# Second expert layer gathers its result rows by slot at the end instead of scattering them per block; weight loads move to a later chunk of the scan

## What was changed

In the second expert layer the per-block scatter goes. SP stores `ys` in slot order, as the first layer does; when all stores have landed, POOL fetches each token's two rows by slot, with 128 indirect DMAs of 128 rows (16 groups of 4 token tiles and 2 rows), and DVE adds them group by group. The three routing steps that made the scatter's targets become one that keeps the slots. In the scan, the loads of the attention's and the experts' weights are issued in chunk 14 instead of chunk 1, and the wait for the `b2` load moves from SP to DVE.

```diff
             def chunk(i, p):
                 if ahead(i, p) and not (isinstance(i, int) and i == 0 and p == 0):
                     load(*ahead(i, p))
-                load_res(i, p)
+                if not (isinstance(i, int) and i == NC // 2 - 1 and p == 1):
+                    load_res(i, p)
                 if behind(i, p):
                     store(*behind(i, p))
-                if isinstance(i, int) and i == 0 and p == 1:
+                if isinstance(i, int) and i == NC // 2 - 1 and p == 0:
+                    load_res(i, 1)
                     folding.loads(sp)
                     raw.loads(sp)
...
-        sp.wait_ge(b2_in, 16)
...
+        dve.wait_ge(b2_in, 16)
...
-            if by_slot:
-                quads(sp, keep_rows)
-                for k in range(AHEAD):
-                    sp.wait_ge(kept[k], 16 * (NB // AHEAD))
+            quads(sp, keep_rows)
+            for k in range(AHEAD):
+                sp.wait_ge(kept[k], 16 * (NB // AHEAD))
+            if dst is None:
                 return
-            for k in range(AHEAD):
-                sp.wait_ge(scattered[k], 32 * (NB // AHEAD))
-            for g in range(NG + AHEAD):
-                if g < NG:
-                    if g >= AHEAD:
-
-                        sp.wait_ge(added, g - AHEAD + 1)
-                    for k in range(2):
-                        sp.dma_start(yg[g % AHEAD][:, k, :, :], pickt[k, g]).then_inc(got[g % AHEAD], 16)
-                if g >= AHEAD:
-                    sp.wait_ge(added, g - AHEAD + 1)
-                    sp.dma_start(dstt[g - AHEAD], x_all[:, Q * (g - AHEAD):Q * (g - AHEAD + 1), :]).then_inc(stored, 16)
+            for g in range(NG):
+                sp.wait_ge(added, g + 1)
+                sp.dma_start(dstt[g], x_all[:, Q * g:Q * (g + 1), :]).then_inc(stored, 16)
             sp.wait_ge(stored, 16 * NG)
...
-            def put(j):
-                pool.wait_ge(ys_s, j + 1)
-                for r in range(BR):
-                    pool.indirect_dma_start(A["picked"], bass.IndirectOffsetOnAxis(
-                        ap=targeti[:, BR * j + r:BR * j + r + 1], axis=0),
-                        ys[j % AHEAD][:, r, :], None).then_inc(scattered[j % AHEAD], 16)
...
-            for j in range(NB + LAG):
-                if j + AHEAD < NB:
-
-                    pool.wait_ge(xT_ps, j + 1)
-                    fetch(j + AHEAD)
-                if j >= LAG and not by_slot:
-                    put(j - LAG)
+            for j in range(NB - AHEAD):
+
+                pool.wait_ge(xT_ps, j + 1)
+                fetch(j + AHEAD)
+            if dst is None:
+                return
+            pool.wait_ge(route, R["posi"])
+            for p in range(AHEAD):
+                pool.wait_ge(kept[p], 16 * (NB // AHEAD))
+            for g in range(NG):
+                if g >= AHEAD:
+                    pool.wait_ge(added, g - AHEAD + 1)
+                for k in range(2):
+                    for q in range(Q):
+                        t = Q * g + q
+                        pool.indirect_dma_start(yg[g % AHEAD][:, k, q, :], None, A["slots"], bass.IndirectOffsetOnAxis(
+                            ap=X.posi[:, k, t:t + 1], axis=0)).then_inc(X.got[g % AHEAD], 16)
...
-                    dve.wait_ge(kept[p] if by_slot else scattered[p], 16 * i if by_slot else 32 * i)
+                    dve.wait_ge(kept[p], 16 * i)
...
-            for g in range(0 if by_slot else NG):
-                dve.wait_ge(got[g % AHEAD], 32 * (g // AHEAD + 1))
+            for g in range(0 if dst is None else NG):
+                dve.wait_ge(X.got[g % AHEAD], 32 * Q * (g // AHEAD + 1))
```

More of the change, by code:

```diff
@@ L756 @@
 AHEAD = 4
-LAG = 3
 ROUND = 1.5 * 2.0 ** 23
@@ L771, in __init__ @@
         self.fetched = [sem(f"fetched{g}") for g in range(AHEAD)]
-        self.scattered = [sem(f"scattered{g}") for g in range(AHEAD)]
+        self.got = [sem(f"rows_got{g}") for g in range(AHEAD)]
         self.gathered = [sem(f"gathered{g}") for g in range(2)]
@@ L789, in __init__ @@
         self.row = sb("row", [P, 1])
-        self.spare = sb("spare", [P, NA])
 class RawExperts:
@@ L814, in setup_experts @@
     iot = sb("iot", [P, NB + CB + NX], mybir.dt.int32)
-    iot2 = sb("iot2", [P, P + NA + 2 * NT + 1 + NA], mybir.dt.int32)
+    iot2 = sb("iot2", [P, P + NA + 2 * NT + 1], mybir.dt.int32)
     small_in, b2_in, high, low, masked, iotas, copied, turned = (
@@ L851, in _ @@
                   channel_multiplier=1).then_inc(iotas, 1)
-        pool.iota(iot2[:, P + NA + 2 * NT + 1:], pattern=[[P, NA]], base=2 * B * T, channel_multiplier=1).then_inc(iotas, 1)
     @block.scalar
@@ L863, in _ @@
     def _(dve):
-        dve.wait_ge(iotas, 8)
+        dve.wait_ge(iotas, 7)
         nc.vector.tensor_copy(X.block_row[:, :], iot[:, 0:NB]).then_inc(copied, 1)
@@ L871, in _ @@
         nc.vector.tensor_copy(X.row[:, :], iot2[:, P + NA + 2 * NT:P + NA + 2 * NT + 1]).then_inc(copied, 1)
-        nc.vector.tensor_copy(X.spare[:, :], iot2[:, P + NA + 2 * NT + 1:]).then_inc(copied, 1)
         dve.wait_ge(turned, 1)
@@ L889, with ffn @@
          "sums_kept", "one", "inverse", "row0", "row1", "row", "held", "id0", "id", "id_held", "second", "token0", "token"]
-ROUTE_END = {False: ["empty", "spare", "target", "targeti"], True: ["posi"]}
-def ffn(nc, ctx, A, X, ident, bank, name, src, dst, by_slot, early=None):
+ROUTE.append("posi")
+def ffn(nc, ctx, A, X, ident, bank, name, src, dst=None, early=None):
     with ExitStack() as tmp:
@@ L927, in ffn @@
         found = sb("found", [P, 2, NA])
-        one, inverse, trow, held, tid, second, token, empty, target = (sb(n, [P, NA]) for n in (
-            "one", "inverse", "trow", "held", "tid", "second", "token", "empty", "target"))
-        tokeni, targeti = (sb(n, [P, NA], mybir.dt.int32) for n in ("tokeni", "targeti"))
+        one, inverse, trow, held, tid, second, token = (sb(n, [P, NA]) for n in (
+            "one", "inverse", "trow", "held", "tid", "second", "token"))
+        tokeni = sb("tokeni", [P, NA], mybir.dt.int32)
         blki = sb("blki", [P, NB], mybir.dt.int32)
@@ L936, in ffn @@
         ys = [sb(f"ys{p}", [P, BR, P]) for p in range(AHEAD)]
-        yg = [] if by_slot else [sb(f"yg{k}", [P, 2, Q, E]) for k in range(AHEAD)]
+        yg = [] if dst is None else [sb(f"yg{k}", [P, 2, Q, E]) for k in range(AHEAD)]
         (eps_set, aggr, rstd_s, xnr, xTp, xTr, logits, L_cp, route, ex_s, sums,
@@ L950, in ffn @@
         xn_kept = [sem(f"xn_kept{p}") for p in range(2)]
-        fetched, scattered, before = X.fetched, X.scattered, 32 * (NB // AHEAD) * X.calls
+        fetched, before = X.fetched, 32 * (NB // AHEAD) * X.calls
         X.calls += 1
         kept = [sem(f"kept{g}") for g in range(AHEAD)]
-        got = [sem(f"got{g}") for g in range(AHEAD)]
         stored = sem("stored")
-        dstt = None if by_slot else dst.rearrange("b t e -> (b t) e").rearrange("(g q p) e -> g p q e", q=Q, p=P)
+        dstt = None if dst is None else dst.rearrange("b t e -> (b t) e").rearrange("(g q p) e -> g p q e", q=Q, p=P)
         normt = A["normed"].rearrange("(g q p) e -> g p q e", q=Q, p=P)
-        pickt = A["picked"][0:2 * B * T, :].rearrange("(k g q p) e -> k g p q e", k=2, q=Q, p=P)
         slott = A["slots"].rearrange("(j r p) e -> j p r e", r=BR, p=P)
@@ L967, in ffn @@
         block = setup_experts(nc, ctx, sb, open_block, A, X, early, ident, bank) if early else open_block()
-        R = {n: k + 1 for k, n in enumerate(ROUTE + ROUTE_END[by_slot])}
+        R = {n: k + 1 for k, n in enumerate(ROUTE)}
         def pairs(eng, count, step):
@@ L1081, in _ @@
                 fetch(j)
-            if not by_slot:
-                pool.wait_ge(route, R["targeti"])
-            for j in range(NB + LAG):
-                if j + AHEAD < NB:
-                    pool.wait_ge(xT_ps, j + 1)
-                    fetch(j + AHEAD)
-                if j >= LAG and not by_slot:
-                    put(j - LAG)
+            for j in range(NB - AHEAD):
[14 more added lines that the diff above has]
+                            ap=X.posi[:, k, t:t + 1], axis=0)).then_inc(X.got[g % AHEAD], 16)
         @block.tensor
@@ L1416, in _ @@
             did("token", v.tensor_copy(tokeni[:, :], token[:, :]))
[L1417 to L1423, removed]
+            did("posi", v.tensor_copy(X.posi[:, :, :], pos[:, :, :]))
             regs = expert_registers(dve)
@@ L2276, in build @@
             experts = Experts(sb, sem)
-            ffn(nc, ctx, A, experts, ident, bank, "ffn1", A["x1"], None, True, raw)
+            ffn(nc, ctx, A, experts, ident, bank, "ffn1", A["x1"], early=raw)
         attention(nc, ctx, A, heads, experts, ident, bank, A["x1"], A["x2"], A["x3"])
-        ffn(nc, ctx, A, experts, ident, bank, "ffn2", A["x3"], A["out"], False)
+        ffn(nc, ctx, A, experts, ident, bank, "ffn2", A["x3"], A["out"])
 INPUTS = dict(x="L0_attn_a_x", Wq="L0_attn_a_Wq", Wk="L0_attn_a_Wk", Wv="L0_attn_a_Wv", Walpha="L0_attn_a_Walpha",
```

(1 more changed line is left out.)

## What the kernel has to compute

```python
def _L0_ffn_ref(x, Wg, W1, b1, W2, b2):
    xs = x.reshape(-1, x.shape[-1])                       # 8192 tokens x 128
    weights, sel = jax.lax.top_k(xs @ Wg, 2)              # 2 of 8 experts
    weights = jax.nn.softmax(weights, axis=1)
    h = jax.nn.relu(jnp.einsum('td,edf->etf', xs, W1) + b1[:, None, :])   # 512 wide
    out_e = jnp.einsum('etf,efd->etd', h, W2) + b2[:, None, :]
    picked = out_e[sel, tok[:, None]]
    return jnp.einsum('tk,tkd->td', weights, picked)
x = x + scan(layernorm(x)); x = x + ffn(layernorm(x)); x = x + attention(layernorm(x)); x = x + ffn(layernorm(x))
```

## Where the time went without the edit

| | |
|---|---|
| time before, median of 3 runs | 2573.34 us (2571.94 to 2579.3) |
| the profiled execution: its own time, its span | 2566.48 us, 2564.7 us |
| busy share PE / DVE / ACT / POOL | 69% / 75% / 56% / 54% |
| blocks of the first expert layer, 913 to 1151 us: PE, DVE, POOL busy; granted clock | 219.09, 186.96, 121.49 us of 238; 1.00 |
| blocks of the second expert layer, 2086 to 2515 us: the same | 312.34, 177.58, 283.17 us of 429; 0.77 |

### Its profile

How to read it: one execution, slowest core, us unless ns; L and a number is a source line. 1 busy time by engine, 2 the same in 40 slices (tenths; PEclk the granted TensorE clock), 3 DMA queues, 4 the chain that set the end, 5 groups by cost and what they waited for, 6 DMA issues and landing times. The chain is left out here.

```text
span 2564.7 us, 59433 instructions
## 1 busy us (share of the span) xinstructions
PE 1759.5 (69%) x16780; PEld 1409.3 (55%) x16781; DVE 1918.4 (75%) x4981; ACT 1444.0 (56%) x3722; POOL 1386.8 (54%) x1511
## 2 busy tenths in 40 slices
PE   4556666666645589983888888888866467777671
PEld 2334444444434278871777777777766245555561
DVE  7689899999977867774898988898957943444346
ACT  5466676666632267761777777787762233443341
POOL 3445454445510055533788888888860056666661
PEclk8678777777765599995999999999985567777776
DMA  1200000000031023331121212211114011111117
GB/s 26 75 21 18 21 17 21 15 23 18 17 100 48 5 70 78 77 67 35 47 54 47 52 49 52 52 51 52 46 33 119 0 36 43 41 42 42 42 40 208
DMA packets 186755, 122.01 MB, mean 48 GB/s; under 512 B 23936, under 2 KB 175392, under 8 KB 186528
## 3 DMA queue, kind: packets, MB, share of 16 engines
q1 hardware_dynamic: 151328, 74.13, 10.6%
q0 software_dynamic: 17920, 36.74, 5.8%
q10 hardware_dynamic: 17280, 8.40, 1.1%
HBM read 66.22 MB, written 44.04 MB: 43 GB/s over the span
## 5 line engine op out<-in xcount | busy, mean ns | idle before, releaser
L1851 POOL TENSOR_TENSOR att_pl<-att_p,att_ph 128x384 f16<-128x384 f32 x512 | 463.1, 920 | 122.7 <-ACT att_ph L2071 112.7
L1067 POOL DMA_INDIRECT ffn_xs<-normed,ffn_tokeni x288 | 287.7, 999 | 447.0 <-DVE posi L1418 150.3
L326 POOL TENSOR_TENSOR sq<-states,qS 128x256 f32<-128x256 f32 x256 | 243.2, 950 | 349.6 <-DVE states L736 308.2
L1251 ACT ACTIVATE ffn_h<-bank,b_cols 128x256 f32<-128x256 f32 x576 | 230.0, 474 | 326.4 <-remote 202.6
L546 ACT ACTIVATE decayed<-states,alpha 128x64 f32<-128x64 f32 x1024 | 272.2, 336 | 215.9 <-DVE states L736 214.6
L2165 DVE TENSOR_REDUCE att_mx<-bank 128x3 f32<-128x384 f32 x512 | 277.7, 551 | 59.2 <-PE bank L1912 53.9
L382 PE MATMUL bank<-sq,ident 128*128 128x128 f32 x1024 | 249.8, 415 | 101.9 <-POOL sq L326 101.9
L2068 ACT ACTIVATE att_p<-bank 128x384 f32<-128x384 f32 x512 | 252.7, 493 | 118.6 <-PE bank L1945 106.2
L382 PEld LDWEIGHTS bank<-sq,ident 128*128 128x128 f32 x1024 | 219.8, 239 | 135.9 <-POOL sq L326 109.2
L1174 PE MATMUL bank<-w_h,ffn_hh 128*128 x1152 | 245.0, 238 | 58.8 <-issue 34.0
L1174 PE MATMUL bank<-w_l,ffn_hh 128*128 x1152 | 243.8, 238 | 22.8 <-issue 22.5
(11 more groups left out here) (336 smaller groups left out, 5306.5 us busy)
## 6 DMA issues: line engine op xcount, KB each, us to landing
slots<-ffn_ys SPq DMA_DIRECT2D x72, 128.0 KB
ffn_x_all<-x SPq DMA_DIRECT2D x16, 512.0 KB, 4.7
normed<-ffn_xn ACTq DMA_DIRECT2D x32, 256.0 KB, 2.3
att_qz<-att_qp SPq DMA_DIRECT2D x256, 32.0 KB
ffn_yg<-picked SPq DMA_DIRECT2D x32, 256.0 KB, 4.6
ffn_xs<-normed,ffn_tokeni POOLq DMA_INDIRECT x288
xin<-in_x SPq DMA_DIRECT2D x64, 64.0 KB, 1.9
xres<-in_x SPq DMA_DIRECT2D x64, 64.0 KB, 2.0
```

The costliest lines, as they stand in the source:

```text
L326: nc.gpsimd.tensor_tensor(sq[:, t, :].rearrange("p (h i j) -> p h i j", h=HL, i=D), states[:, t, :].rearrange("p (h i j) -> p h i j", h=HL ...
L1067: pool.indirect_dma_start(xs[j % AHEAD][:, r, :], None, A["normed"], bass.IndirectOffsetOnAxis(ap=tokeni[:, BR * j + r:BR * j + r + 1], ax ...
L1251: nc.scalar.activation(h32[b][:, c, :], bank[2 + 2 * b + c // 2][:, BS * (c % 2):BS * (c % 2) + BS], ACT.Relu, bias=X.b1[:, bass.ds(e, 1), c],
L1851: nc.gpsimd.tensor_tensor(pl[:, h % RP, :], p32[:, h % RP, :], ph[:, h % RP, :], ALU.subtract).then_inc(low_done, 1)
```

## On the chip

Faster: a run takes 3.1% less time than it did.

| | before | after |
|---|---|---|
| time, median | 2572.64 us (2570.61 to 2579.3, 4 runs) | 2494.03 us (2490.03 to 2495.57, 4 runs) |
| ratio | | 0.9693, 95% interval 0.9671 to 0.9715 |
| span of the profiled execution | 2564.7 us | 2488.3 us |

A forecast was written before the change was run, and what follows sets the result against it. POOL's four indirect DMAs and DVE's wait for scattered buffers were taken to hold the blocks, POOL's fetches the tail. -190 + 124 - 20 - 2 = -88 us gave 2485 us, set at 2487 for a slightly slower second layer; range 2474 to 2506.

The forecast's parts named there:

- The blocks: Second expert layer: blocks take the first layer's pace, 3.35 us instead of 6.03, at full clock: 190 us saved.
- The tail: After the last block: 128 serial fetches at 1.25 us take 160 us; 168 us in all, 124 us more.
- The scan: DVE's 21.9 us wait for input queued behind the weights goes with their loading in chunk 14: about 20 us saved.
- The 2 us of the routing steps and the moved wait: Routing and the moved wait: fewer routing steps and the moved wait together save 2 us.
- The end: After the last add: the sum gives no term for any change there.

## Afterwards

### Why the prediction was right, and where a step missed

The forecast was 2487 us and faster; measured were 2494 us, 79 us (3.1%) less than before and 7 us more than forecast. The sum was -190 us in the blocks, +124 us in the tail, -20 us in the scan and -2 us elsewhere.

**The main cause.** The kernel is faster because the blocks of the second expert layer no longer contain the scatter, and so have two indirect DMAs instead of four: 72 blocks went from 6.03 to 3.35 us each, 190 us less, of which the new tail gives 123 us back. The loads that moved in the scan give 20 us more. That the number of indirect DMAs makes the pace stands on five measurements of the same block. A common stretch is one of over 0.3 us in which no engine but POOL begins an instruction; the last column is the time from the end of the matmul that ACT's relu waits for to the start of the relu (median):

| indirect DMAs a block | what was done with them | us a block, middle of the layer | common stretches | matmul to relu, us |
|---|---|---|---|---|
| 2 | the changed kernel | 3.42 | none | 1.2 |
| 3 | one more fetch, no computation waits for it | 4.71 | 20.8 of 235 us | 3.7 |
| 4 | two more fetches, no computation waits for them | 6.17 | 74.9 of 308 us | 5.3 |
| 4 | the scatter (before) | 6.36 | 107.7 of 318 us | 3.3 (0.1 to 6.8) |
| 2, and two multiplications on POOL | no further DMA | 4.24 | 5.3 of 212 us | 0.6 |

A third indirect DMA adds 1.3 us, the fourth 1.5 us, though POOL needs 1.25 us for each and has 0.9 us to spare in a block with two. The sum of POOL's time is 3.75 us with three and 5.0 us with four, both well under the block. POOL's time is a bound of its own: with the multiplications it is 4.2 us, the block takes just that, and TensorE waits 39 us over these blocks for fetched rows. With three and four fetches no wait of TensorE over these blocks names them. What comes on top there shows as TensorE's results reaching ScalarE (ACT), DVE and POOL late, and with four fetches also as gaps inside chains of matmuls. With three fetches the granted clock was 1.00, so that price is not the clock's.

**The blocks: right, and the size to the microsecond, but for a reason that was only half seen.** The step took the pace from the first layer, which does the same work with two indirect DMAs: 190 us forecast, 190.1 us measured, with the clock at 1.00 (0.77 before). It named POOL's four issues and DVE's wait for scattered buffers as what held the blocks. The second was a misreading. The profile puts 142 us of DVE's waits before the row writes down to a DMA, but each of these waits ends 0.13 to 0.23 us after the semaphore of TensorE's last matmul changes, while the scatter of that buffer had ended 19 us before (median). With eight row buffers instead of four the kernel before took 2568 us and kept its pace, and with two more fetches that no computation waits for the changed kernel went back to 6.17 us a block. The number of indirect DMAs was the cause, at a price above POOL's own. Taking the pace from a stage that already ran in the new form kept the error out of the sum; a sum by POOL's time for four indirect DMAs would have got 5.0 us a block before, and 1.65 x 71 = 117 us instead of 190.

**The tail: right.** 128 fetches at 1.25 us were forecast as 160 us and began over 158.8 us; the whole tail was 166.7 us for 168. With the fetches replaced by plain loads, which bring the wrong rows, it was 43 us. The Trainium skill, in "Perfetto Trace Analysis", section "DMA Instruction — SWDGE (GPSIMD)", says that the profiled end of such a DMA is when the descriptors are made and not when the data has moved. The trace agrees: POOL's last row takes 0.94 us, and the adds that wait for its data begin 2.52 us after its start.

**The scan: right.** 20 us forecast. With the move of the loads alone the kernel took 2549.8 us, a ratio of 0.9916 (0.9899 to 0.9934), 21 us, and DVE's 22.4 us of waiting for inputs fell to 1.6 us. So the input had stood behind the 4 MB of weights, which SP issued before it. The Trainium skill, in "DMA: Bandwidth & Descriptors", section "Queues, rings and completion order", says that on each DMA engine the descriptors of one issuer are consumed in ring order; the wait of 22.4 us, which went when the order of issue changed, agrees.

**The 2 us of the routing steps and the moved wait did not show.** Between the first row writes of the two layers the kernel gained 0.6 us, and before the first layer no more than with the loads alone.

**The end: the step that missed.** The sum let the end behind the last add stand at its old 6 us. It took 17.3 us. Up to the end of the last add the trace was 87.6 us ahead of the kernel before, against 88 us in the sum; then 11.2 us were lost. The last store was issued 2.8 us after its adds, and POOL's 44 semaphore clears took 11.4 us instead of 3. All four kernels that end in 128 fetches show it (the changed one, and it with one more fetch a block, with two more, and with the multiplications): 16.4 to 17.3 us from the last add to the end. With plain loads it was 5.8 us, and with 64 fetches 6.1 us. So it comes with the long train of fetches. The range up to 2506 us held it.

**What stays open.** What the engines share that an indirect DMA fills is not shown. The sizes fit one account, argued and not shown: about 1.4 us of such work for each DMA and 0.5 us for the rest of a block, and a train at 1.25 us runs ahead of it by 0.15 us each, 19 us after 128, which is when the last slow clear ends (10 to 19 us behind the last fetch). That account forecast 4.7 us for three DMAs a block before it was measured, and the quick end after 64. The fetched rows are no part of what is left over: DVE adds the last ones 2.52 us after their fetch starts. Whether TensorE's matmuls end late or only their signals come late cannot be told, as the profile models the ends of matmuls. With four indirect DMAs the clock fell too (0.77 with the scatter, 0.90 with fetches), and its share of the block is not separated. Whether it counts DMAs or their rows was not tried, nor whether it depends on the profiler's recording, since every time here comes with a profile.

### What to carry to other kernels

Where a stage of the kernel already runs in the form that a change gives to another, take the new pace from there: it holds costs that no engine's busy time shows. Here indirect DMAs cost by their number, in the blocks and in the tail alike; a move from beside the compute to behind it pays only if the blocks were held by them, and between two and three of them a block is where that began here. When a wait is put down to a DMA, look when that DMA ended: here it had ended 19 us before, and more buffers for it gained nothing. Loads that are needed late belong behind the inputs that are needed soon, when one queue carries both.

### What the runs showed of the hardware

- With three or four indirect DMAs of 128 rows per 4.7 to 6.2 us, all engines but POOL have common stretches of 0.3 to 1.4 us in which they begin nothing (20.8 of 235 us and 74.9 of 308 us), even in the middle of a chain of matmuls; with two per 3.4 us there are none. With two, and POOL multiplying for 1.85 us a block, there are 5.3 of 212 us.
- In the same blocks ACT's relu begins 1.2 us after the matmul that it waits for with two indirect DMAs, 3.7 us with three and 5.3 us with four fetches. From ACT to DVE the handoff takes 0.03 us in all of them.
- After 128 such DMAs at 1.25 us, a store that waits for DVE is issued 2.8 us late and single semaphore clears take up to 1.4 us, 10 to 19 us after the last one, though the fetches themselves keep their 1.25 us to the end. After 64, with a pause of 5 us among them, nothing is seen.
- The granted clock of the blocks was 0.77 before and 1.00 after; with three indirect DMAs it was 1.00, and with four as fetches 0.90.
